# Products of the identity on TensorE before two stretches of waiting in a two-layer graph kernel

**Profiler page.** One profiled execution on the slowest core, in us unless ns is written; L12 is line 12 of the kernel. 1 busy time (PEld: TensorE's weight loads), 2 busy tenths in 40 slices (PEclk: granted clock), 3 DMA queues, 4 the chain that ended last, 5 costly groups with the idle time before them and its releaser, 6 DMA issues. The chain is left out here.

```text
span 1235.3 us, 23225 instructions
## 1 busy us (share of the span) xinstructions
PE 1104.0 (89%) x7114; PEld 587.2 (48%) x7114; DVE 973.3 (79%) x2179; ACT 750.6 (61%) x1114; POOL 631.8 (51%) x458
## 2 busy tenths in 40 slices
PE   3889999899899899999999996999967999999985
PEld 1223233323323323323323322777756888888864
DVE  3888888888888888888888885555568899999952
ACT  3565676666666667667567563655646666666641
POOL 4466656655656666656565632556412444444442
PEclk7899999999999999999999997999988999999998
DMA  6635425534544552652652512223413233333220
GB/s 136 132 81 120 94 89 108 93 101 94 93 104 91 110 101 78 143 86 75 128 94 77 88 49 63 75 84 100 137 53 111 95 112 92 104 110 92 77 61 18
DMA packets 88377, 115.81 MB, mean 94 GB/s; under 512 B 9856, under 2 KB 61440, under 8 KB 88320
## 3 DMA queue, kind: packets, MB, share of 16 engines
q1 hardware_dynamic: 87280, 114.40, 38.0%
q10 hardware_dynamic: 1040, 0.72, 0.3%
HBM read 81.54 MB, written 33.55 MB: 93 GB/s over the span
## 5 line engine op out<-in xcount | busy, mean ns | idle before, releaser
L568 DVE TENSOR_REDUCE row_max_f<-nat_ps_f 128x1 f32<-128x512 f32 x512 | 326.9, 683 | 79.2 <-PE nat_ps_f L804 77.4
L345 POOL TENSOR_TENSOR masked_f<-probs_f,maskT_f 128x1024 f32<-128x1024 f32 x123 | 262.1, 2131 | 241.6 <-DVE masked_f L599 108.6
L459 ACT ACTIVATE probs_f<-st_ps_f 128x1024 f32<-128x1024 f32 x256 | 251.3, 1023 | 82.5 <-PE st_ps_f L817 81.4
L804 PE MATMUL nat_ps_f<-k_stack_f,q_stack_f 96*128 96x512 bf16 x512 | 168.3, 394 | 45.6 <-DVE row_max_f L568 24.3
L599 DVE TENSOR_TENSOR masked_f<-probs_f,maskT_f 128x1024 f32<-128x1024 f32 x123 | 170.6, 1387 | 0.5
L835 PE MATMUL out_ps_f<-masked_f,v_stat_f 128*32 128x512 f32 x1024 | 143.3, 610 | 0.5 <-DVE masked_f L610 0.5
L804 PEld LDWEIGHTS nat_ps_f<-k_stack_f,q_stack_f 96*128 96x128 bf16 x512 | 40.3, 98 | 217.6 <-DVE row_max_f L568 146.7
L835 PE MATMUL out_ps_f<-probs_f,v_stat_f 128*32 128x512 f32 x1024 | 138.6, 614 | 0.6 <-issue 0.2
L817 PE MATMUL st_ps_f<-q_stack_f,k_stack_f 108*128 108x512 bf16 x512 | 134.2, 381 | 0.3
L1594 ACT ACTIVATE g_E<-g_tm,g_neg_top 128x512 f32<-128x512 f32 x128 | 90.5, 710 | 17.3 <-DVE g_neg_top L1815 17.3
L326 POOL TENSOR_SCALAR adj_is_f<-adj_in_f 128x512 bf16<-128x512 int32 x64 | 95.3, 1490 | 3.3 <-DMA adj_in_f<-in_adj 3.3
(11 more groups left out here) (168 smaller groups left out, 1827.9 us busy)
## 6 DMA issues: line engine op xcount, KB each, us to landing
adj_in_f<-in_adj SPq DMA_DIRECT2D x16, 1024.0 KB, 5.2
g_neg<-neg SPq DMA_DIRECT2D x32, 512.0 KB, 3.4
part<-qk_part_f SPq DMA_DIRECT2D x16, 768.0 KB, 3.3
q_stack_f<-part SPq DMA_DIRECT2D x90, 128.0 KB, 4.3
k_stack_f<-part SPq DMA_DIRECT2D x90, 128.0 KB, 7.5
neg<-neg_out_f SPq DMA_DIRECT2D x16, 512.0 KB, 8.8
x_in_f<-in_x SPq DMA_DIRECT2D x16, 256.0 KB, 2.8
attn<-attn_sb_f SPq DMA_DIRECT2D x16, 256.0 KB, 2.0
```

The costliest lines, as they stand in the source:

```text
L345: nc.gpsimd.tensor_tensor(masked[:, u % 2, 2:4, :], probs[:, u % 2, 2:4, :], maskT[p][:, 0, u % CH, :].rearrange("p (a n) -> p a n", a=1). ...
L459: nc.scalar.activation(probs[:, u % 2, 2 * pair:2 * pair + 2, :], st_ps[:, 2 * pair:2 * pair + 2, :], ACT.Exp, scale=SCALE).then_inc(exp_d ...
L568: nc.vector.tensor_reduce(row_max[:, g, k // 2, c:c + 1], nat_ps[:, j, :], AX_X, ALU.max).then_inc(nat_used, 1)
L804: nc.tensor.matmul(nat_ps[:, j, :], q_stack[p][0:KROWS, h, c * P:(c + 1) * P], k_stack[p][0:KROWS, h, :], start=True, stop=True).then_inc( ...
```

**Starting point.**

| | before |
|---|---|
| median of 3 runs | 1236.16 us (1231.58 to 1237.74) |
| the profiled execution's own time | 1237.07 us |
| its span in the profile | 1235.3 us |
| TensorE busy | 1104.0 us (89%) |
| VectorE busy | 973.3 us (79%) |
| ScalarE busy | 750.6 us (61%) |
| GpSimd busy | 631.8 us (51%) |
| mean granted TensorE clock | 0.968 |

**Task.**

```python
# x (16, 512, 128), adj (16, 512, 512)
def layer0(src, adj_matrix, ...):                  # 8 heads of 16, R = 4 relations
    q, k = heads(src @ Wq + bq), heads(src @ Wk + bk)
    attn = softmax(q @ k.T / sqrt(dh), axis=-1)
    out = sum((attn * (adj_matrix == r)) @ heads(src @ Wv[r] + bv[r]) for r in range(R))
    x = _ln(src + merge(out) @ Wo + bo, g1, beta1)
    return _ln(x + gelu(x @ W1 + b1) @ W2 + b2, g2, beta2)

def _gat(h, adj, W, a, out_features):
    Wh = jnp.matmul(h, W)
    e = leaky_relu(Wh @ a[:F] + (Wh @ a[F:]).T)
    att = softmax(where(adj > 0, e, NEG), axis=1)
    return att @ Wh

def layer1(x, adj, ...):
    h = _gat(_gat(x, adj, W1, a1, F), adj, W2, a2, F)
    h = _layernorm(x + h, g_ln1, b_ln1)
    return _layernorm(h + relu(h @ w_ff1 + b_ff1) @ w_ff2 + b_ff2, g_ln2, b_ln2)
```

**Change tried.** Fp32 products of the 128x128 identity with itself are put into TensorE's stream at three places: eight once the identity is made and before the first transposes of x, three after these transposes, and 24 between `spread(1, 0, 1)` and `gather_first(0, 2)`. Nothing reads what they write, and they signal nothing. The first now wait for `made` at 1 ahead of the old wait for 2.

```diff
             if not general:
+                pe.wait_ge(made, 1)
+                spin(nc, st_ps[:, 3, 0:P], ident_f, 8)
                 pe.wait_ge(made, 2)
             turn_x(0)
+            if not general:
+                spin(nc, st_ps[:, 3, 0:P], ident_f, 3)
             pe.wait_ge(w_in, 16 * 4)
             project_qk(0, 0)
...
+def spin(nc, out, ident, times):
+
+    for _ in range(times):
+        nc.tensor.matmul(out, ident[:], ident[:], start=True, stop=True)
...
         weigh(1, 1)
         spread(1, 0, 1)
+        spin(nc, f_ps[1][:, 0:P], ident_f, 24)
         gather_first(0, 2)
         spread(0, 1, 0)
         weigh(2, 0)
```

**Outcome.** The edit hardly moved the run time (-0.32%).

| | before | after |
|---|---|---|
| median (20 runs each) | 1235.16 us (1231.44 to 1239.63) | 1231.62 us (1228.52 to 1236.09) |
| ratio, with 95% interval | | 0.9968 (0.9957 to 0.9980) |
| span of the profiled execution | 1235.3 us | 1230.0 us |
| TensorE busy | 1104.0 us (89%) | 1111.2 us (90%) |
| mean granted TensorE clock | 0.968 | 0.966 |

The ratio times 1235.16 us is a gain of 4.0 us (2.5 to 5.3). Single executions of either kernel scatter over 8 us, so the 5.3 us between the two profiled spans is not the gain; the traces say where time went, the ratio how much.

The account below looks back on a forecast made before the run. The prediction held that TensorE is not short of time in both places but waits, then works slowly. It summed 2.55 + 1.2 to about 3.8 us gained and predicted 1232.0 us, between 1227.0 and 1237.0.

Parts of the forecast that it names:

- The 24 products fit into the idle time before the first gather: Passage to the graph encoder: the 24 products, 48 instructions, take 5.6 us and fit into TensorE's 6.21 us of idle time.
- They keep the clock up, and the gather gives back 2.55 us: Encoder's first gather: at full clock it takes 3.75 us instead of 6.30, giving back 2.55 us.
- All of it is carried to the end: The first gather's 2.55 us comes ahead of full pipelines and should reach the kernel's end.
- The second gather counts for nothing: Encoder's second gather, 5.34 us, follows a gap left empty; nothing is counted for its 1.6 us.
- The opening gives 1.0 to 1.4 us, through the q and k projections: Opening: eleven products raise the clock before the q and k projections, making the chain to the stacks 1.0 to 1.4 us shorter.
- The transfers move with the earlier parts, and this gain too is carried to the end: Opening: first scores wait for the stacks, so its 1.2 us is real if transfers move, and should reach the end.
- The rival, 24 products at low clock that hold back the gather to near 1240 us: Passage: products take up to 11 us, delaying the first gather some 5 us; kernel near 1240 us; no separate chance given.

**Why the prediction was right.**

Main cause of the outcome: TensorE idles in two places ahead of work that other engines wait for, and the added products let that work run at full clock. The larger part lies in the passage to the graph encoder, where the first gather (32 fp32 instructions) took 3.85 us instead of 6.30. The kernel became 4.0 us faster (ratio 0.9968, 0.9957 to 0.9980); 3.8 us were predicted. With the passage's products alone it took 1233.31 us against 1235.29 (2.7 us less by the ratio), with the opening's alone 1233.02 us (2.3 us less). The four kernels together (mean 1235.26 us without either, 1233.33 with the opening's, 1232.46 with the passage's, 1231.40 with both) put the passage at (2.80 + 1.93) / 2 = 2.4 us and the opening at (1.93 + 1.06) / 2 = 1.5 us, each give or take 1.0 us by the scatter of the runs. The first three means are of one sitting and the fourth of another, whose medians of the kernel before differ by 0.13 us.

- *The 24 products fit into the idle time before the first gather: right.* 5.6 us were reckoned for them; they took 5.52, and 0.85 us of idle time is left.
- *They keep the clock up, and the gather gives back 2.55 us: right for the gather itself.* It took 3.85 us in all four kernels with the products, and 6.18 to 6.30 us in the four without. The Trainium skill, "TensorE: Matmul & The Clock Gate", What's actually happening, says that the throttled state is the default and that activity releases it; the granted clock of 1.00 instead of 0.55 in this stretch agrees.
- *All of it is carried to the end: right, and a little more arrives.* From the start of the first gather to the end of the profiled execution, the four kernels without the products took 323.0 to 323.2 us, the three with them and nothing added in the gaps behind 320.1 us each: 3.0 us, against 2.55 forecast. The 2.4 us by the times, give or take 1.0, hold this too. In between it is uneven. At the start of the third gather 2.4 us are there (33.8 to 34.0 us behind the start of the first, 31.5 with the products). Up to the four products behind the third gather it is 1.5 or 3.0 us (40.2, 41.7, 40.2 and 41.6 us without, 38.6 to 38.7 with), as the third gather takes 4.66 us in two of the kernels without and about 6.25 in the other two. That difference of 1.5 us is made up again behind the sixteenth gather: where the third gather was short, the encoder's last twelve fp32 products of 128x512 take 15.8 us, in the other kernels named here 14.3 to 14.5. The 3.0 us thus hang also on where the clock falls later, which the prediction did not reckon with.
- *The second gather counts for nothing: right in the sum, though not in its length.* It grew from about 5.3 to 6.3 us, since the clock now falls in the next gap (mean 0.65 from 920 to 925 us). The third gather starts 18.3 us behind the start of the second with and without the products, so this was absorbed in a later wait. The third is on the path: 4.66 or 6.25 us without the products, 5.6 to 5.7 with them. With products in the two later gaps as well, both gathers took 3.8 us and the stretch from the first gather to the four products behind the third 36.4 us, a further 2.3 us, of which 0.6 us were left at the end of that one profiled execution (319.5 us from the first gather).
- *The opening gives 1.0 to 1.4 us, through the q and k projections: right in mechanism, slightly low in size.* The parts of q and k are stored at 14.10 to 14.11 us in all four kernels with the opening's products, and at 15.60 and 15.71 us in two without them whose loads landed equally early: 1.5 to 1.6 us. ScalarE's copy of k starts at 10.33 instead of 11.83 us; this copy comes behind both projections, each of which is 0.9 us shorter, and then waits only for ScalarE's own copies of q. The other 1.05 us between the two profiles first compared (store at 16.65 us before) is the load of the k bias that landed late; it did so in two of the four profiles without the products, and the unchanged kernel had the early landing as well, so that share was luck of the draw. In the trace of before this load ended the 2.92 us of idle time ahead of the q projection, and the prediction passed over it.
- *The transfers move with the earlier parts, and this gain too is carried to the end: the first half right, the second not shown.* The first scores start at 25.6 to 26.2 us with the products, at 26.8 to 28.7 without. But the clock then stays low from about 13.6 to 37.5 us (16.2 to 33.3 us in the first trace of before, to beyond 43 us in the second), and the v projection at 55.91 us moves to 55.27 us only; in four profiles without the products it stands at 53.65 to 56.07 us, in three with them at 55.27 to 55.40. At 56 us no profile shows the 1.5 us; with the opening's later gaps filled too, it stood at 53.67 us. The encoder's first gather starts at 908.4 to 912.8 us in the four profiles without the opening's products and at 909.9 to 911.7 in the four with them, a scatter in which 1.5 us cannot be seen. That the opening pays at all rests on the times, whose interval for it alone (0.4 to 4.2 us) is wide.
- *The rival, 24 products at low clock that hold back the gather to near 1240 us: did not happen.* The clock was 1.00 when they began in all four kernels, and they took 5.52 us.

**What to carry to other kernels.**

Look for a gap of TensorE of some microseconds with a low granted clock behind it, and then for the engine that waits for the slow work: only this second row makes the gap worth filling. Reckon the filler at the full-clock rate of the same instructions, leave it out where nothing hangs on the next work, and look at the next gap too: here the clock that was held up in one fell in the next. Measure a stretch to the end of the kernel as well: two more filled gaps gave 2.3 us up to the third gather, and 0.6 us were left of it at the end. A change of 0.3% is judged by many runs and by one stretch measured in several traces, not by two spans.

**What the runs showed of the hardware.**

- The granted clock printed for the first 8 us is 1.00 in every kernel, also where the transposes of x take 1.09 us for four, against 0.60 us at full clock later; the window of the kernel before, run once more:

```profile
0.00:8.00 8.00, 1.09 (x4) 0.72 (x4) 4.45 (x4) 5.49 (x3) 6.87 (x15) 1.00 0.61 165
```

  The durations decide there. The Trainium skill, "TensorE: Matmul & The Clock Gate", Seeing it yourself, warns against full trust in single records of the throttle, and this row bears that out.
- The clock also falls for short stretches in the full attention pipeline, at other places in each execution: the mean from 130 to 140 us is 0.83 before and 1.00 after, from 450 to 460 us it is 1.00 before and 0.83 after. Over the 20 runs after, faster executions have the higher mean clock (correlation -0.77); over 32 runs of the kernel before the correlation is only -0.33. So these falls can be a part of the scatter of 8 us, and that they cause it is not shown.
- A load of 0.5 KB landed 3.4 to 3.8 us after its issue in six profiles, and 5.8 and 6.2 us in two, with the same loads in the queue ahead of and behind it.
